# A causal attention and expert block: which engine makes the low parts of the probabilities

## What was changed

GpSimd makes all low parts of the probabilities; before, it made 30% of the tiles of the first nine units of each head and all from the tenth on. The waits of TensorE follow the list `LO_ON_POOL`, which is worked out from `POOL_SHARE`.

```diff
-POOL_SHARE = 30, 100
+POOL_SHARE = 100, 100
```

## What the kernel has to compute

```python
# x: 2048 x 128; 16 heads of 64; 8 experts, top 2
latent_kv = x @ w_kv_down
k, v = split(latent_kv @ w_kv_up); q = x @ w_q
att = softmax(where(causal, q @ k.T / 8, -inf))      # each head, 2048 x 2048
x = layernorm(x + (att @ v) @ w_out)
w, idx = top_k(x @ Wg.T + bg, 2); w = softmax(w)
y = relu(x @ W1.T + b1) @ W2.T + b2                  # all 8 experts
x = layernorm(x + sum_e comb[e] * y[e])              # comb: w at idx, else 0
```

## Baseline

| what | before |
|---|---|
| median of 3 runs | 840.65 us (839.56 to 843.1) |
| profiled execution | 840.13 us, span 838.3 us |
| granted TensorE clock, mean | 0.974 |
| PE (TensorE matmul) busy | 788.0 us, 94% |
| DVE (VectorE) busy | 672.0 us, 80% |
| ACT (ScalarE) busy | 464.8 us, 55% |
| POOL (GpSimd) busy | 535.6 us, 64% |
| low parts of probabilities on POOL / DVE | 480 / 96 |

### One profiled run, no edit

One profiled execution on the slowest core, in us unless ns is written; L12 is line 12 of the kernel. 1 busy time (PEld: TensorE's weight loads), 2 busy tenths in 40 slices (PEclk: granted clock), 3 DMA queues, 4 the chain that ended last, 5 costly groups with the idle time before them and its releaser, 6 DMA issues. The chain is left out here.

```text
span 838.3 us, 28088 instructions
## 1 busy us (share of the span) xinstructions
PE 788.0 (94%) x11373; PEld 511.6 (61%) x11373; DVE 672.0 (80%) x1684; ACT 464.8 (55%) x809; POOL 535.6 (64%) x536
## 2 busy tenths in 40 slices
PE   6799999999999999999999999999999999889994
PEld 2245666566656665666566656566666678767773
DVE  3988888888888888888888888888888824766678
ACT  4336655666566566656656666566556582224442
POOL 5638595859585858595768676867778692113331
PEclk9769999999999999999999999999999999969998
DMA  4520404040404040403041304221323200000001
GB/s 139 130 58 2 84 9 99 2 89 2 99 2 90 2 99 3 89 17 84 2 90 35 66 5 87 52 50 21 71 52 89 79 3 2 2 1 1 0 1 51
DMA packets 18778, 38.96 MB, mean 46 GB/s; under 512 B 2704, under 2 KB 10288, under 8 KB 18544
## 3 DMA queue, kind: packets, MB, share of 16 engines
q1 hardware_dynamic: 16608, 35.68, 19.1%
q10 hardware_dynamic: 2064, 1.70, 0.6%
HBM read 5.53 MB, written 1.05 MB: 8 GB/s over the span
## 5 line engine op out<-in xcount | busy, mean ns | idle before, releaser
L1287 POOL TENSOR_TENSOR prob_lo<-prob 128x512 f16<-128x512 f32 (+1 forms) x480 | 474.2, 1010 | 181.2 <-ACT prob L840 178.2
L840 ACT ACTIVATE prob<-bank 128x512 f32<-128x512 f32 (+1 forms) x576 | 328.2, 573 | 258.5 <-PE bank L589 234.6
L1008 DVE TENSOR_REDUCE part_max<-bank 128x1 f32<-128x512 f32 x384 | 238.2, 682 | 42.9 <-PE bank L539 41.5
L605 PE MATMUL bank<-v_ext,prob 128*128 128x65 f16 x2176 | 213.6, 194 | 13.6 <-DVE heads_out L1048 13.6
L586 PE MATMUL bank<-ops 128*128 128x512 f16 (+3 forms) x640 | 223.1, 349 | 0.4 <-ACT prob L840 0.4
L605 PEld LDWEIGHTS bank<-v_ext,prob 128*128 128x128 bf16 x2176 | 166.9, 99 | 92.4 <-issue 34.1
L589 PE MATMUL bank<-ops 96*128 96x512 f16 (+3 forms) x640 | 221.6, 351 | 0.0
L606 PE MATMUL bank<-v_ext,prob 128*128 128x64 f16 x2176 | 212.3, 195 | 0.0
L606 PEld LDWEIGHTS bank<-v_ext,prob 128*128 128x128 bf16 x2176 | 157.3, 98 | 34.3 <-issue 0.3
L616 PE MATMUL bank<-v_ext,prob_lo 128*128 128x65 f16 x2176 | 159.8, 194 | 0.9 <-POOL prob_lo L1287 0.8
L1005 DVE CUSTOM_DVE_ANT_0 bank<-bank,mask_qk 128x128 f32<-128x128 f32 (+3 forms) x256 | 117.7, 521 | 6.2 <-PE bank L539 4.7
(11 more groups left out here) (162 smaller groups left out, 1249.7 us busy)
## 6 DMA issues: line engine op xcount, KB each, us to landing
ops<-pair_qk SPq DMA_DIRECT2D x62, 256.0 KB, 4.4
ops<-pair_qk SPq DMA_DIRECT2D x15, 512.0 KB, 4.6
w2T<-pair_qk SPq DMA_DIRECT2D x8, 256.0 KB, 5.6
w1T<-pair_qk SPq DMA_DIRECT2D x7, 256.0 KB, 5.8
w_cur<-w_all ACTq DMA_DIRECT2D x7, 192.0 KB, 4.7
x_sb<-in_L_attn_x_dram SPq DMA_DIRECT2D x4, 256.0 KB, 4.5
oT<-in_L_attn_w_kv_up_dram SPq DMA_DIRECT2D x1, 1024.0 KB, 8.4
ops<-pair_qk SPq DMA_DIRECT2D x8, 128.0 KB, 2.9
```

The lines of the kernel that those rows point to most:

```text
L605: nc.tensor.matmul(acc, lhs, v_ext[h][:, kb, 0:VW], start=fresh, stop=False, skip_group_check=True)
L840: nc.scalar.activation(prob[:, n % RING, 0:width], score_bank[n % 2][:, 0:width], ACT.Exp).then_inc(exps, 1)
L1008: ins = nc.vector.tensor_reduce(part_max[:, t, g:g + 1], src[:, 0:n], AX.X, ALU.max)
L1287: nc.gpsimd.tensor_tensor(prob_lo[:, n % RING, 0:width], src, hi_of(src), ALU.subtract).then_inc(lo_pool, 1)
```

## Expected

The prediction took TensorE to set the pace, with its wait for the previous head's normalised output on the path. It counted 0.6 us for half of the heads: 840.65 - 4.8 = 835.9 us, predicted as 836 us, range 829 to 844 us.

## On the chip

Run time went down by 2.4%.

The kernel took 820.62 us (median, 818.98 to 822.08) against 840.53 us for the kernel before: a ratio of 0.9757, 95% interval 0.974 to 0.9774. That is 19.9 us less, where the prediction had 4.8 us.

What follows compares the result with a forecast made beforehand.

Steps and rivals of the forecast that it cites:

- TensorE sets the pace: Attention stage: TensorE was taken as the pacing engine, 8.20 of 9.00 us busy even at the start of a head.
- its wait for the normalised output of the head before: Head starts: TensorE's wait for VectorE's output was said to be on the path, about 0.85 us per head.
- step 4: Head starts: TensorE's waits for the normalised output were put at 13.6 us in all, about 0.85 us in each of 16 heads.
- GpSimd should just keep up: Head starts: five more pieces bring GpSimd to about 8.4 of 9.00 us busy; TensorE takes a low part two units late.
- one low part of 0.69 us: VectorE ahead of the output: without this piece the output comes about 0.6 us sooner, leaving some 0.25 us of wait.
- The 9.6 us: Head starts: the time that would go if both kinds of head gained in full, bringing the kernel to 831 us.
- up to 0.73 us more: Heads where GpSimd stood idle: it will now be busy, so longer negated maxima eat up to 0.73 us of the gain.
- 8 x 0.6 = 4.8 us: Head starts: a gain of 0.6 us counted for half of the heads, where negated maxima already began inside a GpSimd piece.
- the sums of VectorE's and GpSimd's work: Attention stage: VectorE loses 69.5 us and GpSimd gains some 90 us, neither sum on the path as such.

## Looking back

### Why the prediction missed

The direction was right, the size was too small by a factor of four: 836 us with a range of 829 to 844 us, against 820.62 us. The main cause of the outcome: at every head start TensorE waited for VectorE, 2.23 us for each pair of heads, and with VectorE's low parts gone from there all of it vanished. A turn of the loop, one pair of heads, went from 82.01 to 79.78 us; seven such turns make 15.6 of the 18.1 us by which the profiled span got shorter (19.9 us between the medians). Moving only the low parts of the first and third unit of each head gave 827.37 us, 13.3 us faster than before; moving only the others gave 845.82 us, 5.1 us slower.

The head starts are of two kinds, which take turns. At the first kind GpSimd stood idle before the change while VectorE negated the maxima, and TensorE waited 0.80 us. At the second kind GpSimd was busy then, and TensorE waited 0.50 + 0.93 us.

1. The prediction said that TensorE sets the pace and that what counts is its wait for the normalised output of the head before. This was right, though it wasn't the only wait (step 4). TensorE's busy time over 130 to 600 us went from 456.67 to 469.06 of 470 us.
2. It said that GpSimd should just keep up. This was right. The estimate was 8.4 busy us in the 9 us at a head start; 8.07 and 7.77 us were measured, and the one wait of TensorE for a GpSimd low part that is shown, 0.76 us at the end of the attention stage, is there before and after.
3. It said that VectorE comes to the output after the negated maxima and one low part of 0.69 us, so that without the low part the output comes about 0.6 us sooner and 0.25 us of wait is left. This step failed, and it is the main error. The first unit's low part also stood ahead. The prediction took the low parts that move to lie where no maxima are taken, but the last four maxima for the new head come right behind the first unit's low part (low part at 337.52 us, maxima from 338.13 us, negated maxima at 340.44 us). VectorE works through this list in order, and the two low parts took 1.2 us of it. No wait for the output was left at either kind. With the first unit's low part alone left on VectorE the kernel took 832.01 us, with the third unit's alone 823.7 us: the overlooked one was the dearer of the two.
4. It put the waits at 13.6 us in all, 0.85 us in each of 16 heads. That is the sum of seven waits of 0.80 us, seven of 0.93 us and one of 1.52 us, all for the output, and it is too narrow. At the second kind of head start TensorE also waited 0.50 us for the negated maxima, before it came to the output. The 9.6 us that the prediction gave for both kinds "in full" were thus no bound.
5. It said that at the first kind GpSimd will now be busy, so that the negated maxima take up to 0.73 us more and eat the gain, and it counted nothing for these heads. The mechanism was right, the size wasn't. From the start of the negated maxima to VectorE's next instruction it was 0.09 us before and 0.52 us after, 0.43 us more, against 1.21 us of low parts gone; the rest, 0.78 us, is about the 0.72 us by which the output came sooner. The mechanism shows by itself where only the later low parts moved: the negated maxima went from 0.17 to 0.86 us with nothing gained ahead, and the kernel lost 5.1 us. A VectorE instruction of 128x8 elements that began inside a GpSimd piece of 1.04 us ended with that piece (378.92 + 0.90 against 378.75 + 1.04 us). In the Trainium skill, "SBUF — State Buffer", section "SBUF: two separate sides", the pair of ports that VectorE and GpSimd share is an exclusive lock, held for a whole instruction by whichever of a GpSimd instruction and a VectorE instruction that needs the pair starts first. The traces agree.
6. It counted 0.6 us for the second kind alone, 8 x 0.6 = 4.8 us. Measured were 0.80 us at the first kind, for which it had nothing, and 1.43 us at the second, seven times each: 15.6 us.
7. It said that the sums of VectorE's and GpSimd's work are not on the path. This is true of the low parts behind the first three units only while the first two hide them. With the first unit's and the third's moved and the others left, a turn took 80.60 us instead of 79.78 us and the kernel 6.7 us more than with all moved: VectorE was then late with its next low part (1.55 us beside a GpSimd piece) and with the low half of V.

The Trainium skill, "Perfetto Trace Analysis", section "Optimizing Scalar/DVE Operations", warns that moving work between VectorE and GpSimd might not help, as they share a port. Here both came out: the full move gave 19.9 us, two thirds of the pieces alone cost 5.1 us.

What stays open is how the 2.6 us in the first head, between 34 and 72 us, divide. Two things changed there. Before, TensorE waited 0.81 us for a maximum of VectorE near 43 us; after, that wait is gone, and one of 1.12 us for the negated maxima stands at 51.34 us. And TensorE's granted clock stood at the lower of its two levels (0.50, 1.2 GHz) until about 54.7 us before and about 47.5 us after. With the first unit's low part alone put back on VectorE, the wait of 0.81 us was back and the clock stayed at 0.50 until about 54 us; with the third unit's alone put back, the wait was gone and the clock rose at about 48 us. But with only VectorE's order changed the wait was there and the clock rose at about 49 us, so one doesn't simply follow from the other, and no run here separates them.

### What to carry to other kernels

When the bottleneck engine waits at a recurring point for an in-order engine, list everything that engine does between its last idle time and the awaited instruction. Each piece can count, adjacent or not; how much it costs depends on what happens beside it (here 11.4 us for the piece further away and 3.1 us for the adjacent one). Take the bound of the gain from all waits of the bottleneck engine in that stretch (here 0.80 + 0.50 + 0.93 us for each pair of heads), not from one row. Changing the order can trade one wait for another when the same engine owes all the results: here the low parts put behind the output gave 847.2 us, 6.9 us slower. And part of a move can cost time where the whole gains it.

### What the hardware showed that was not expected

- VectorE's low part, 0.69 us by itself, took 1.55 us when it started 0.03 us into a GpSimd piece of 1.04 us: it ended 0.54 us after that piece. For that long the two engines worked in turn, not side by side.
- GpSimd's wide pieces (128x512) barely suffered from VectorE's: 1045 ns on average before, 1042 ns after, with 96 pieces of VectorE no longer beside them. The narrow ones (128x256) went from 695 to 614 ns, and that is most of the fall of the common mean from 1010 to 994 ns.
- An engine's idle gap can be useful: with GpSimd idle for 1.07 us at the right moment, the negated maxima took 0.17 us instead of 0.60 us, and the third unit's low part, left on VectorE in every head, cost just 3.1 us over the whole kernel.
